# Reordering two queues and moving the first routed products into attention

## What was changed

In SyncE's queue, the two early loads of units 1 and 3 go ahead of that unit's other work, and the wait ahead of the row loads of the second and third batch asks for lower counts. In GpSimd's queue, the sum of attention rows and normed rows of a pair goes to the end of its round. In the next to last unit of attention, the first two tiles of the routed stage are loaded, transposed (in place of a free bank of the projections), rounded and split; the gate and up products of tile 0 stand between the score blocks of that unit, and those of tile 1 between the score blocks of the last one. They are left out of the routed stage's first two turns.

```diff
             return not isinstance(i, int) or RING * i + w + ahead < UNITS
+        def closing(i, w):
+            return isinstance(i, int) and i == TURNS - 1 and w == RING - 2
         def slot_use(i, w):
             return w % RING, i + (w // RING + 1)
...
             def step(i, w):
                 m, b = w % 2, i * (RING // 2) + w // 2
+                if isinstance(i, int) and i == 0 and w in (1, 3):
+                    sp.wait_ge(xr_ready, 4 if w == 1 else 12)
+                    load_early(w // 2 + 1)
                 if m == 1 and not (isinstance(i, int) and RING * i + w == 1):
                     sp.wait_ge(normed, count(i, w, 1, -1))
                     store_s(b - 1)
                 if m == 0 and exists(i, w, 8):
                     sp.wait_ge(xt_ready, b + 3)
                     if not (isinstance(b, int) and b < 1):
-                        sp.wait_ge(xr_ready, b * 4 + 12)
+                        sp.wait_ge(xr_ready, {1: 8, 2: 16}[b] if isinstance(b, int) and b < 3 else b * 4 + 12)
                     rows(b + 4, w // 2 % 2, xst, xst_in)
                 if exists(i, w, 1):
                     max_rows(i, w + 1)
                 if exists(i, w, AHEAD - 1):
                     pack(i, w + AHEAD - 1)
-                if isinstance(i, int) and i == 0 and w in (1, 3):
-                    sp.wait_ge(xr_ready, 4 if w == 1 else 12)
-                    load_early(w // 2 + 1)
             def store_s(b):
                 sp.dma_start(s_d[bass.ds(b * N, N), :].rearrange("(j p) c -> p j c", p=P), sst[:, :, :])\
                   .then_inc(s_out, 16)
+            def load_in(h, p):
+                sp.dma_start(xin[:, p, :], xs_d[bass.ds(q_of(h, p) * P, P), :]).then_inc(xin_in[p], 16)
             def body(i):
                 for w in range(RING):
                     step(i, w)
+                    if closing(i, w):
+                        for j in range(2):
+                            sp.wait_ge(scattered[j], 16 * B)
+                        sp.wait_ge(zero_out, 16 * PADS)
+                        load_in(0, 0)
+                        load_in(0, 1)
             pairs(sp, body)
-            for j in range(2):
-                sp.wait_ge(scattered[j], 16 * B)
-            sp.wait_ge(zero_out, 16 * PADS)
-            def load_in(h, p):
-                sp.dma_start(xin[:, p, :], xs_d[bass.ds(q_of(h, p) * P, P), :]).then_inc(xin_in[p], 16)
             def pair_rows(t, b):
                 return t[bass.ds(b * N, N), :].rearrange("(j p) c -> p j c", p=P)
...
             def load_pair(b, p):
                 sp.dma_start(x2[:, p, :, :], pair_rows(xn_d, b)).then_inc(x2_in[p], 16)
-            load_in(0, 0)
-            load_in(0, 1)
             sp.wait_ge(normed, UNITS)
             store_s(B - 1)
             sp.wait_ge(s_out, 16 * B)
...
                         g.indirect_dma_start(out=rb[:, p, j, :], out_offset=None, in_=ys_d,
                                              in_offset=bass.IndirectOffsetOnAxis(ap=idx3[:, p, j:j + 1], axis=0))\
                          .then_inc(r_in[p], 16)
-                if now:
-                    pool.wait_ge(fin_in[p], h * 48 + 48)
-                    g.tensor_tensor(sx[:, p, :, :], sl[:, p, :, :], nl[:, p, :, :], ALU.add).then_inc(s_added, 1)
                 if last:
                     pool.wait_ge(z_silu, b)
                     pool.wait_ge(s_added, b)
...
                     pool.wait_ge(gated, b)
                     wait(pool, o_out[p1], h1 * 16)
                     g.tensor_tensor(ob[:, p1, :, :], o1[:, p1, :, :], xl[:, p1, :, :], ALU.add).then_inc(o_done, 1)
+                if now:
+                    pool.wait_ge(fin_in[p], h * 48 + 48)
+                    g.tensor_tensor(sx[:, p, :, :], sl[:, p, :, :], nl[:, p, :, :], ALU.add).then_inc(s_added, 1)
             pair.engine = pool
             shared_pairs(pair)
...
                 a_.activation(PT[gr][:, kt, hp * 512:hp * 512 + 512], ps[:, ST + c % 2, :], ACT.Exp,
                               scale=DH ** -0.5).then_inc(exp_done, 1)
+            def xf_round_two():
+                act.wait_ge(xf_ready, 2)
+                a_.activation(xTf[:, :, 0, :], ps[:, PROJ, :].rearrange("p (t c) -> p t c", t=2), ACT.Copy).then_inc(xf_hi, 2)
             def o_copy(i, w, gr):
                 act.wait_ge(pv_done, count(i, w, 2, gr + 1))
                 wait(act, ot_ready, count(i, w, 1, -1))
...
                 exps(i, w, 3)
                 if w % 2 == 1 and exists(i, w, AHEAD):
                     xt_copy(i * (RING // 2) + (w // 2 + 3), (w // 2 + 1) % 2)
+                if closing(i, w):
+                    xf_round_two()
                 exps(i, w, 4)
                 exps(i, w, 5)
                 o_copy(i, w, 0)
...
                     act.wait_ge(ht_ready, q)
                     wait(act, y_ready, q - 2)
                     a_.activation(hTs[:, p1, 0, :], ps[:, 4, :], ACT.Copy).then_inc(ht_hi, 1)
-                if nxt:
+                if nxt and not (isinstance(q, int) and q == 0):
                     xf_round(*((h, 1) if p == 0 else (h + 1, 0)))
             turn.engine = act
             turns(turn)
...
                                           o[:, gr, :, :, 0:DH], inv[:, gr, :, :, :].to_broadcast([P, 2, 4, DH]), ALU.mult)
                 ins.then_inc(normed, 1)
+            def xf_rest_two():
+                dve.wait_ge(xf_hi, 2)
+                v.tensor_tensor(xTf[:, :, 1, :], ps[:, PROJ, :].rearrange("p (t c) -> p t c", t=2),
+                                xTf[:, :, 0, :].bitcast(F32), ALU.subtract).then_inc(xf_lo, 2)
             for c in range(3):
                 moments(c)
...
                 if w % 2 == 1 and exists(i, w, AHEAD):
                     xt_rest(i * (RING // 2) + (w // 2 + 3), (w // 2 + 1) % 2)
                 ahead(5)
+                if closing(i, w):
+                    xf_rest_two()
                 if not first:
                     norm(i, w - 1)
                 ahead(6)
...
                 scores_alone(0, 1, c)
             pe.wait_ge(rank_read, 1)
+            here_reg, was_reg, next_reg = (nc.alloc_registers(name, engines=[mybir.EngineType.PE])
+                                           for name in ("here", "was", "next"))
+            def product(bank, width, stationary, moving, chunks, at, hi_there, lo_there):
+                for n, (xp, wp) in enumerate(TERMS):
+                    if n == 0:
+                        pe.wait_ge(hi_there, at)
+                    if n == 2:
+                        pe.wait_ge(lo_there, at)
+                    for k in range(chunks):
+                        ins = mmul(ps[:, bank, 0:width], stationary[:, xp, k * P:(k + 1) * P], moving(wp, k),
+                                   start=(n == 0 and k == 0), stop=(n == 2 and k == chunks - 1))
+                return ins
+            def gate_up(q, p, here, half):
+                def weights(part, k):
+                    return (WHI, WLO)[part][:, bass.ds(here + k, 1), half * F:(half + 1) * F]
+                return product(2 * p + half, F, xTf[:, p, :, :], weights, KD, q + 1, xf_hi, xf_lo)
+            def xf_two():
+                pe.wait_ge(v_copied, UNITS)
+                for p in range(2):
+                    pe.wait_ge(xin_in[p], 16)
+                    for k in range(KD):
+                        ins = transpose(ps[:, PROJ, p * N + k * P:p * N + (k + 1) * P], xin[:, p, k * P:(k + 1) * P])
+                ins.then_inc(xf_ready, 2)
+            def first_tiles():
+                pe.wait_ge(w_split, WRING * SPLITS)
+                for reg in (here_reg, was_reg):
+                    nc.regs_load(reg, half_at[0:1, 0:1])
+                nc.regs_load(next_reg, half_at[0:1, 1:2])
             def step(i, w):
                 m, par = w % 2, w // 2 % 2
                 first = isinstance(i, int) and RING * i + w == 0
...
                     if not first:
                         wait(pe, normed, count(i, w, 1, -1))
                     max_t(i, w + 1)
+                last = isinstance(i, int) and RING * i + w == UNITS - 1
                 both(i, w, 0)
                 both(i, w, 1)
                 if not first:
                     weighted(i, w - 1, 1)
+                if closing(i, w):
+                    xf_two()
                 both(i, w, 2)
                 both(i, w, 3)
+                if closing(i, w):
+                    first_tiles()
+                    gate_up(0, 0, nc.snap(here_reg, min_val=0, max_val=2 * WRING - 2), 0).then_inc(gate_ready, 1)
+                if last:
+                    gate_up(1, 1, nc.snap(next_reg, min_val=0, max_val=2 * WRING - 2), 0).then_inc(gate_ready, 1)
                 if exists(i, w, 2):
                     if exists(i, w, AHEAD - 1):
...
                     out_t(i, w - 1)
                 both(i, w, 6)
                 both(i, w, 7)
+                if closing(i, w):
+                    gate_up(0, 0, nc.snap(here_reg, min_val=0, max_val=2 * WRING - 2), 1).then_inc(up_ready, 1)
```

(35 more changed lines are left out.)

## The computation

```python
xn = layernorm(x)                                   # x: 16 x 256 x 256
q, k, v = xn @ Wq + bq, xn @ Wk + bk, xn @ Wv + bv  # 16 heads of 16 dims
s = softmax(q k^T / 4) v + xn                       # per batch and head
e = argmax(xn @ router_w.T)                         # one of 8 experts per token
xr = xn * sigmoid(top logit)                        # masked to the expert's tokens
routed = (up * silu(gate)) @ down_proj[e]           # gate, up = xr @ gate_up_proj[e], 512 each
shared = (silu(xn @ sg) * (xn @ su)) @ sd
out = x + s * silu(shared + routed)
```

## Baseline

| what | value |
|---|---|
| median of 3 runs | 759.06 us (753.37 to 762.98) |
| profiled execution | 751.95 us, span 750.4 us |
| TensorE busy (matmul) | 667.5 us, 89% of the span |
| GpSimd busy | 297.1 us, 40% |
| granted TensorE clock, 345 to 355 us | 0.83 |
| the same, 355 to 366 us | 0.61 |
| the same, 366 to 377 us | 0.50 |
| the same, 377 to 388 us | 0.80 |
| TensorE busy in 600 to 730 us | 117.17 of 130.00 us |
| xin<-xs_d, median from issue to landing | 2.1 us |

### Profiler output for the unedited kernel

How to read it: one execution, slowest core, us unless ns; L and a number is a source line. 1 busy time by engine, 2 the same in 40 slices (tenths; PEclk the granted TensorE clock), 3 DMA queues, 4 the chain that set the end, 5 groups by cost and what they waited for, 6 DMA issues and landing times.

```text
span 750.4 us, 17259 instructions
## 1 busy us (share of the span) xinstructions
PE 667.5 (89%) x5438; PEld 545.1 (73%) x5439; DVE 437.2 (58%) x933; ACT 329.5 (44%) x693; POOL 297.1 (40%) x330
## 2 busy tenths in 40 slices
PE   0778596999999999998999999999999998888992
PEld 0456474767777767665578888888889998888991
DVE  6765975888888888886034444444444444443431
ACT  1341264767777777766533332233333333332331
POOL 8000055444361727000002566666002565556664
PEclk9775588999999999999589999999999999999997
DMA  8463465777676868541026243441113444553443
GB/s 273 154 175 66 85 172 130 191 155 181 150 187 141 199 151 186 131 120 27 30 81 215 61 133 133 134 140 56 56 49 103 145 129 134 156 167 126 150 131 99
DMA packets 90236, 99.45 MB, mean 133 GB/s; under 512 B 9712, under 2 KB 84336, under 8 KB 90192
## 3 DMA queue, kind: packets, MB, share of 16 engines
q1 hardware_dynamic: 83200, 76.98, 38.9%
q0 software_dynamic: 6992, 21.90, 9.2%
HBM read 50.34 MB, written 22.81 MB: 97 GB/s over the span
## 4 chain that ended last, share of the span: by engine, by line
PE 61%; issue 13%; POOL 10%; DVE 7%; DMA 3%; SPq 3%; ACT 2%; POOLq 0%; DVEq 0%; ACTq 0%
PE ps L1389 22%; PE ps L1230 10%; PE ps L1137 9%; PE ps L1254 7%; PE ps L1184 6%; PE ps L1191 3%; POOL rb L624 3%; POOL o L633 3%; POOL sx L629 2%; SPq L360 2%; DVE mx L967 2%; PE ps L1416 2%; DMA xa<-xn_d 1%; DMA s_d<-sst 1%; PE ps L1153 1%
## 5 line engine op out<-in xcount | busy, mean ns | idle before, releaser
L967 DVE TENSOR_REDUCE mx<-ps 128x2 f32<-128x512 f32 x256 | 164.6, 678 | 38.9 <-PE ps L1206 38.5
L1230 PE MATMUL ps<-QP,KP 50*128 50x256 f32 x512 | 104.5, 324 | 9.7 <-DMA QP<-mm 5.5
L1230 PEld LDWEIGHTS ps<-QP,KP 50*128 50x128 f32 x512 | 74.8, 197 | 43.5 <-issue 14.7
L1206 PE MATMUL ps<-KP,QP 48*128 48x256 f32 x512 | 104.3, 324 | 2.2 <-DVE mx L967 2.0
L1389 PE MATMUL ps<-WHI,xTf 128*128 x312 | 101.8, 408 | 0.6 <-ACT xTf L756 0.6
L1416 PE MATMUL ps<-xT,SHI 128*128 128x256 f32 x512 | 89.2, 287 | 0.9 <-ACT xT L777 0.8
L718 ACT ACTIVATE PT<-ps 128x512 f32<-128x512 f32 x128 | 69.6, 595 | 31.0 <-PE ps L1230 30.8
L718 ACT ACTIVATE late<-ps 128x512 f32<-128x512 f32 x128 | 72.3, 588 | 20.0 <-PE ps L1230 20.0
L534 POOL DMA_DIRECT2D WRAW<-in_wgu x16 | 9.1, 567 | 180.5 <-PE ps L1389 122.7
L1206 PEld LDWEIGHTS ps<-KP,QP 48*128 48x128 f32 x512 | 74.6, 196 | 4.0 <-DVE mx L967 3.2
L1416 PEld LDWEIGHTS ps<-xT,SHI 128*128 128x128 f32 x512 | 74.5, 196 | 1.3 <-issue 1.0
(11 more groups left out here) (164 smaller groups left out, 1324.5 us busy)
## 6 DMA issues: line engine op xcount, KB each, us to landing
QP<-stag SPq DMA_DIRECT2D x96, 128.0 KB, 3.5
KP<-stag SPq DMA_DIRECT2D x96, 128.0 KB, 4.1
WRAW<-in_wgu POOLq DMA_DIRECT2D x16, 512.0 KB, 4.9
xin<-xs_d SPq DMA_DIRECT2D x39, 128.0 KB, 2.1
ys_d<-yb SPq DMA_DIRECT2D x39, 128.0 KB, 1.7
x_all<-in_x SPq DMA_DIRECT2D x4, 1024.0 KB, 9.5
xn_d<-xnr SPq DMA_DIRECT2D x8, 512.0 KB, 2.9
late<-xn_d SPq DMA_DIRECT2D x16, 256.0 KB, 3.4
```

What stands on the lines that cost most here:

```text
L967: v.reduce_max(mx[:, w % 2, 2 * hp:2 * hp + 2, j], SA[c % 3], AX.X).then_inc(s_reduced, 1)
L1206: return mmul(SA[c % 3][:, h, :], q[:, col + j * P:col + (j + 1) * P], k[:, col:col + N], start=True, stop=True, tile_position=(HALF * (s ...
L1230: return mmul(ps[:, ST + c % 2, h * N:(h + 1) * N], k[:, col + kt * P:col + (kt + 1) * P], q[:, col:col + N], start=True, stop=True, tile_ ...
```

## A guess before measuring

The prediction took queue waits to bound the opening and pair stage, and TensorE, the slower engine at half clock, attention's last units. Its terms summed as 759 - 6 + 3.5 - 14 = 742.5 us, range 731 to 753.

## Measured

Faster: a run takes 4.0% less time than it did.

The changed kernel took 730.24 us (median of 4 runs, 723.8 to 735.6), the kernel before 756.21 us (751.58 to 762.98) in the same comparison: a ratio of 0.9597, with a 95% interval of 0.9515 to 0.9679. The ratios here leave out executions that are over 1.5% above the fastest of the same kernel, among them two of the changed kernel's five, the profiled one included; the medians and ranges do not. It is faster by about 4%, just outside the predicted range. The profiled execution of it, with a span of 734.0 us, is the longest of its executions, which reach down to 723.63 us; so its trace is read for stages, and the totals come from the medians.

What follows compares the result with a forecast made beforehand.

Steps and rivals of the forecast that it cites:

- The mechanism of the pair stage: Pair stage: with the sum last, GpSimd's wait for loads no longer delays their release, and TensorE's row waits go; 14 us off.
- 14 us off: Pair stage: TensorE's 12.8 us of waits for its rows should go and the tail shorten a little.
- 9.6 us of its own work in a round: Pair stage: TensorE's own work was put at 9.6 us per 10.6 us round.
- The 8.7 us that it gave GpSimd: Pair stage: GpSimd's own work was put at about 8.7 us per 10.6 us round.
- I take 6 us off: Opening of attention: SyncE's wait on the scatter's counter should go, with some smaller ones around it; 6 us off.
- a loss of 3.5 us: End of attention and routed stage's start: 7 us later, about 3.5 us come back, net plus 3.5 us.
- longer by 7: Attention's last two units: 24 moved products at a partly lower clock and an input stall put attention's end 7 us later.
- 3.5 back at the start of the routed stage: Routed stage's start: products leave it, but the third tile's rows still wait for the last store; about 3.5 us return.
- 5.6 at full and 11 at half: Attention's last two units: the 24 moved products take 5.6 us at full clock and 11 us at half.
- the stall: End of attention: the new transposes wait for input rows loaded behind the last max rows; TensorE stalls about 3 us.

Runs made afterwards that it cites:

- the input loaded earlier: The full change, with the first two input tiles also loaded ahead of the last max rows, once the last projection has been read: 728.89 us, ratio 0.9673 to the kernel before.

## Afterwards

### Why the prediction was wrong, and what held

**The main cause of the gain is the place of one sum in GpSimd's queue.** With that sum moved to the end of its round and nothing else changed, the kernel went from 756.61 to 731.41 us. Before, GpSimd waited 40.8 us in 14 rounds for loads that the sum needs, and only behind it finished the pair before, whose end lets SyncE issue the next loads and the rows that TensorE waits for. With the sum last the wait is 0.2 us, and a round of the pair stage takes 9.12 us in place of 10.32. From the first VectorE sum of the stage to the end, four traces with the sum in its old place show 158.6 to 161.6 us, four with it last 140.4 to 141.4. The page "Perfetto Trace Analysis" of the Trainium skill (Optimization Strategies) says that when the matmul engine is idle for other engines, those that block the critical path are to be improved; this trace agrees, as the chain before the change ran through GpSimd's sum (1.27 us) and product (1.26 us) of each round, and 10% of the whole chain lay on GpSimd.

**The mechanism of the pair stage was foreseen; the term was mis-sized.** The prediction took 14 us off, by TensorE's wait of 12.8 us for its rows and a shorter tail. The traces show 20.7 us. The wait was sized rightly: in the 14 rounds TensorE was shown idle for 13.0 us before and for 0.4 in the changed kernel. The step that failed is that it counted a wait as idle time alone. Behind the two longest of these waits, 2.33 and 2.10 us, the granted clock fell, to 0.87 over each of the two rounds, and TensorE was busy for 10.8 us in each of them, where it was busy for 9.3 in the other rounds with a wait. Over the 14 rounds its busy time for the same 1059 matmuls was 131.5 us and is 127.3, 4.2 less, of which 3.0 lie in these two rounds. The remaining 3.9 us come at the end: the last sum followed the one before by 6.1 us, now by 2.9, and the tail behind it is 0.7 us shorter. The prediction gave TensorE 9.6 us of its own work in a round, which holds the slower time too; now a round takes 9.12. The 8.7 us that it gave GpSimd are about 7.7 (from 610.42 to 621.98 us in the trace before, less the wait of 3.83), which the sum did not use.

**In the opening the step "I take 6 us off" failed by its size.** Before, SyncE stood up to 9.8 us at once in its wait on the scatter's counter, with the next unit's max rows behind it. The prediction priced the one wait of TensorE for such a row, 5.5 us. The third to the ninth unit moved together by 9.3 us (59.7 to 50.4 us), 7.9 of them between the transposed maxima of the fifth and the sixth unit (16.6 to 8.7 us). There the trace before has the wait, up to 123.26 us, and behind it the granted clock was 0.50 from 124 to 128 us, with TensorE busy throughout: half of these 4 us, an estimate, is about 2 us more. Much of the rest is a later wait of TensorE for VectorE's maximum, 1.2 us, which the two runs with SyncE's changes alone still show. From 120 to 140 us the granted clock was 0.83 before and 0.83 and 0.85 in both other runs with the old wait, and 1.00 in each of the five traces with the lower counts. The page "TensorE: Matmul & The Clock Gate" of the Trainium skill (What's actually happening) says that the clock is gated by how busy the engine has been recently; the trace agrees in that the stretch behind the wait is the one at the lower clock. At attention's end the measurement differs from that: TensorE was shown busy for 22.0 of 22.0 us (355 to 377 us of the changed kernel), and the clock stayed at 0.50. The two edits of SyncE's queue together took the kernel to 739.88 us, the lower counts alone to 741.15. So the counts are enough for this gain. The medians fall by 16.7 and 13.8 us, more than the 9.4 and 11.5 us by which the ninth unit's maximum came earlier in the traces of those runs; the traced executions were not the middle ones, 751.95 us before against a median of 756.61.

**At attention's end the sign was right and the cost was set too low.** The prediction had a loss of 3.5 us: the two last units longer by 7, 3.5 back at the start of the routed stage. The moved products alone made the kernel 7.1 us slower (763.75 against 756.61), and without them, with both queues changed, it took 719.95 us, 10.3 below the full change; by the ratios it is 5 to 6 us in either comparison. All that was named is there: the input's wait behind the last max rows (1.8 us of TensorE's time, and 1.6 more until the input is rounded), six products at 2.86 us in place of 1.40, and the third tile's rows, which still wait for the last store (2.46 us) and then 2.10 us to land. What was set wrong is how much of the work meets the lower clock, and what comes back. From the start of the next to last unit (its transposed maximum) to the end of attention's last weighted sums the kernel before took 21.8 us; with the products moved three traces show 35.8 us (the full change), 34.7 (the products alone) and 26.6 (the input loaded earlier), so 14.0, 12.9 and 4.9 longer in place of 7. Of that, only 0 to 1.0 us were won back by the end of the third tile's gate products, in place of 3.5. In the changed kernel's trace all 24 products ran at half (11.5 us, where the prediction had 5.6 at full and 11 at half) and the stall came on top. Then, in the gap for the store and the rows, TensorE stood still, and the 18 products behind it took 5.23 us, where they took 2.83. How long the clock stays at its lower level differs between executions; why is open.

**The sum.** Predicted were 16.5 us less than 759.06; measured are 26.0 us less than 756.21. Two gains set too low outweighed one loss set too low. The runs do not add exactly: the sum alone (25.2) and SyncE alone (16.7) come to 41.9 us, both together measured 36.7. A part of this is spread. The stretch from the ninth unit's maximum to the last output copy of the routed stage took 413.9 us in the trace before and 414.3 to 418.6 us in four kernels with the same code there, so the trace before is on the short side. What remains of it is open.

### What to carry to other kernels

In a queue that keeps its order, an instruction that waits for data not yet landed belongs behind those that are ready, above all behind the one whose end releases the next load; here that was worth 25 us for three moved lines. A wait's price is not only its length: where TensorE's clock fell behind a wait, here in the opening and in two rounds of the pair stage, the work after it cost too. Work moved into a stage fills idle time only if the stage has it at the clock that the work will meet, so read the granted clock of that stretch first.

### What was not expected of the hardware

The point at which the clock returns at attention's end differs between executions of nearly the same code: all four groups of six products took 2.86 to 2.92 us in the changed kernel's trace, three of four with the products alone (the fourth 1.58), and 2.18, 2.86, 1.58 and 1.60 with the input loaded earlier. In the changed kernel's trace the clock did not rise from 355 to 377 us, though TensorE was shown busy throughout (22.0 of 22.0 us, clock 0.50).
